# One-hot matrices of a graph kernel: a comparison with a scalar a partition for each tile, in place of one comparison of two broadcast tensors

## The chip, the cores and the metric

The kernel runs on one core of a Trainium2 chip. The metric is device time in microseconds (us) of one execution; the time of the kernel before is the median of three runs.

## What is computed

The input is a graph of 6250 nodes with 256 features each and 206250 edges, sorted by destination node, each with one of 8 relation types. The block adds three things to the node features: a graph network of three layers, a mixer with attention and a feed-forward part, and a mixture of 8 experts. What matters here is the graph network. Each of its layers is, in the reference:

```python
def _rgcn_layer(x, W, root, bias, src, dst, seg):
    agg = jax.ops.segment_sum(x[src], seg, num_segments=N_REL * N_NODES)
    agg = agg.reshape(N_REL, N_NODES, -1)
    return jnp.einsum('rnd,rde->ne', agg, W) + x @ root + bias
```

So a node receives, for each of its incoming edges, the features of the edge's source node times the weight matrix of the edge's relation, summed over the edges. All arithmetic is fp32.

## The kernel before, in words

**Tables.** The kernel turns the order of the layer round: it first multiplies every node's features by all 8 relation matrices and stores the result in HBM as a table of 6250 x 8 rows of 256 numbers (`table[l]`, one for each layer l). An edge then needs one row of that table, that of its source and its relation, and the sum over edges is all that is left.

**Tiles, chunks, windows.** The edges are cut into tiles of 128 (an edge a partition) and chunks of 4 tiles; 403 chunks hold them. The nodes are cut into 50 windows of 125. Because the edges are sorted by destination, a window needs a run of some 8 chunks; a chunk at the border of two windows is used for both.

**Gathers.** GpSimd (POOL) issues one indirect DMA for each tile (L499): it reads 128 row numbers from `gather_idx` in SBUF and fetches 128 rows of the table into one quarter of a slot of `ring`. The ring has 7 slots of one chunk. Before the four gathers of a chunk, POOL waits on the semaphore `slots_free`, which TensorE raises when it has gone past a chunk. That is 1612 gathers a layer and 4836 in all. POOL does nothing else while the layers run. Sync (SP) waits for the landed chunks in their order and counts them on `chunks_ready` (L428, L433).

**One-hots.** `targets` in SBUF holds the destination node of each edge: column t has the 128 destinations of tile t. VectorE (DVE) keeps the 125 node numbers of the window in `nodes_now`, the same row in every partition, made by `set_nodes` (L940), a tensor_scalar which adds a scalar of each partition to 125 columns. For each tile it makes the matrix of 128 edges x 125 nodes that has a 1 where the edge ends at the node. The helper `onehots` does so for several tiles in one instruction (L933), by comparing two tensors that are both read with broadcasting: the destinations, repeated along the nodes, and the node numbers, repeated along the tiles.

**Sum.** TensorE multiplies the one-hot of a tile, as stationary matrix, with the gathered rows and adds up a window's tiles in PSUM (`ps_out`, L1303). Then VectorE takes the sum out of PSUM and adds the base (`summing`, L982).

**Order.** Each window has six static units (`unit`), a chunk each, with the last of them for the border chunk, and before that last one a loop over the chunks that remain (`more_units`). A static unit makes four one-hots of a chunk into one of two buffers `onehot`, 500 columns, once the chunk has landed and TensorE has used the buffer (`onehot_used`). A unit of the loop makes twice two one-hots, into two buffers `onehot_more` of 250 columns, each when TensorE has used it (`more_used`). Other work of the window lies between the units on VectorE and TensorE in a fixed order: in layer 1 the products for the next table and the projections of the mixer, in layer 2 also its feed-forward part, in layer 3 the experts.

**Between layers.** POOL begins a layer's gathers when the whole table of that layer is stored.

The lines that the change touches are L932 to L935 and the two calls, L959 and L971.

Of the kernel before, what the change touches and what calls it, by code (L numbers as in the profile page):

```python
# [26 lines left out]
WIN = 125  # L27
WIN_A = 112
TILE = 128
TILES = 4  # L30
RING = 7
STATIC = 6
HALF = 2


def gps_program(nc, t):
    nodes, D = t["x"].shape
# [34 lines left out]
    with ExitStack() as ctx:  # L72
        ctx.enter_context(nc.allow_non_contiguous_dma(reason="a few vectors go to a feature a partition"))

        def sb(name, shape, dt=FP32):
            return ctx.enter_context(nc.sbuf_tensor(name, shape, dt))

        def sem(name):
            return ctx.enter_context(nc.semaphore(name))
# [12 lines left out]
        targets = sb("targets", [128, TB * 128])  # L92
        ring = sb("ring", [128, RING * TILES * D])
        onehot = [sb(f"onehot{i}", [128, TILES, WIN]) for i in range(2)]
        onehot_more = [sb(f"onehot_more{i}", [128, HALF, WIN]) for i in range(2)]
        nodes_now = [sb(f"nodes_now{i}", [128, WIN]) for i in range(2)]
# [148 lines left out]
        onehot_ready = sem("onehot_ready")  # L245
        onehot_used = sem("onehot_used")
        more_ready = [sem(f"more_ready{i}") for i in range(2)]
# [54 lines left out]
        def apart(eng):  # L302


            eng.sem_inc(waits_apart, 1)
# [10 lines left out]
        def read_int(eng, at, top):  # L316
            ap = bounds[0:1, bass.ds(at, 1)] if not isinstance(at, int) else bounds[0:1, at:at + 1]
            return eng.value_load(ap, min_val=0, max_val=top)
# [447 lines left out]
        def _(dve):  # L766
# [162 lines left out]
            def whole_number(reg, top):  # L929
                return dve.snap(reg, min_val=0, max_val=top)  # L930

            def onehots(out, n, nodes, col, count):  # L932
                return nc.vector.tensor_tensor(  # L933
                    out, targets[:, bass.ds(col, count)].unsqueeze(2).broadcast_to([128, count, n]),
                    nodes.unsqueeze(1).broadcast_to([128, count, n]), ALU.is_equal)  # L935

            def set_nodes(l, w):

# [4 lines left out]
            def unit(l, w, i):  # L943

                if i == STATIC - 1:
                    more_units(l, w)
                k = (l * NW + w) * STATIC + i
                if i == STATIC - 1:
                    pos = dve.snap(read_int(dve, LAST + w, LAST_TOP))
                    dve.reg_mov(start, pos)  # L950
                else:
                    pos = dve.snap(whole_number(start, LAST_TOP) + i)
                dve.wait_ge(chunks_ready, pos + landed)
                col = dve.snap((pos % UNITS) * TILES)
                if k >= 2:
                    dve.wait_ge(onehot_used, k - 1)
                if i == 0:
                    dve.wait_ge(nodes_set, l * NW + w + 1)
                onehots(onehot[i % 2][:, :, :], WIN, nodes_now[w % 2][:, :], col, TILES).then_inc(onehot_ready, 1)  # L959

            def more_units(l, w):

                first = dve.snap(whole_number(start, LAST_TOP) + (STATIC - 1))
                with dve.Fori(first, dve.snap(first + read_int(dve, MORE + w, UNITS))) as pos:
                    n = whole_number(done, MORE_TOP)
                    dve.wait_ge(chunks_ready, pos + landed)
                    col = dve.snap((pos % UNITS) * TILES)
                    for h in range(2):
                        dve.wait_ge(more_used[h], n)
                        apart(dve)  # L970
                        onehots(onehot_more[h][:, :, :], WIN, nodes_now[w % 2][:, :],  # L971
                                dve.snap(col + h * HALF), HALF).then_inc(more_ready[h], 1)
                    dve.reg_mov(done, dve.snap(n + 1))

            def summing(l, w):
# [9 lines left out]
            def layer(l, body, tail):  # L985

                nonlocal landed
                landed = dve.snap(passes * (l * CHUNKS) + 1)
                dve.reg_mov(start, 0)
                set_nodes(l, 0)  # L990
                for w in range(NW):
                    prev = window(w - 1) if w else None
                    unit(l, w, 0)
                    unit(l, w, 1)
                    if prev:
                        summing(l, w - 1)
                    set_nodes(l, w + 1)
                    body(window(w), prev, lambda i: unit(l, w, i))
                summing(l, NW - 1)
                with dve.Fori(0, passes) as _:  # L1000
                    dve.sem_inc(slots_free, 1)
                tail(window(NW - 1))
# [37 lines left out]
            for c in range(K):  # L1040
                last = nc.vector.tensor_tensor(
                    kexp[:, :, c * QK:(c + 1) * QK],
                    qk_all[:, :, QK:2 * QK].rearrange("p (w c) j -> p w c j", c=K)[:, :, c, :],
                    kb[:, c, :].unsqueeze(1).broadcast_to([WIN, NW, QK]), ALU.subtract)
# [564 lines left out]
```

## Time and profile before

| what | us |
|---|---|
| median of three runs | 6747.53 (6746.42 to 6752.94) |
| the profiled execution, its own time | 6755.5 |
| its span, first to last instruction | 6753.8 |

A profile is of one execution. PE is TensorE's matmuls, DVE is VectorE, ACT is ScalarE, POOL is GpSimd, SP is Sync; a q behind the name means the instruction queue of the engine. "Busy" is time in which an instruction ran. "Idle before" is the time that an engine stood still ahead of an operation, followed by what released it; "issue" is a wait for nothing that the profile shows. Lines are those of the kernel, and a helper's instructions all carry the helper's line.

### The profile page before, as it was taken

To read this page: it belongs to the slowest core of one execution; us is meant where nothing else is said; L and a number is where in the kernel's file an instruction comes from. 1 tells how busy PE (TensorE), PEld (TensorE's weight loads), DVE (VectorE), ACT (ScalarE), POOL (GpSimd) and SP (SyncE) were. 2 spreads that over 40 slices of the span, in tenths; PEclk is the share of its full clock that TensorE was granted. 3 is DMA by queue.
4 is the path that set the end of the run, shared out by engine and by line. 5 is a ranking of instruction groups with operands and counts; after the bars stand their busy time and mean duration, and the time that the engine had idled before them with its cause. 6 is when DMAs were issued, how large, how long until landed. Compare 5 with 4: busy or idle time off the path is not lost.

```text
span 6753.8 us, 83553 instructions
## 1 busy us (share of the span) xinstructions
PE 5453.7 (81%) x23059; PEld 4018.0 (59%) x23059; DVE 2047.0 (30%) x5553; ACT 1065.9 (16%) x2754; POOL 4759.3 (70%) x4909
## 2 busy tenths in 40 slices
PE   7977777777777778888888888886888888888888
PEld 3445555555555545666666666664667777666666
DVE  3321111111221223333233323332444444444444
ACT  2211111111111111111111111110222222222222
POOL 0047777777777757777777777775777777777774
PEclk9998888888988889999999999998999999999999
DMA  6554444444444444445444444444333333333332
GB/s 189 167 152 133 133 138 136 133 134 134 134 134 134 134 130 128 148 142 146 143 142 142 142 142 142 143 142 131 113 112 112 113 112 113 112 113 112 112 114 76
DMA packets 363708, 888.56 MB, mean 132 GB/s; under 512 B 96222, under 2 KB 189232, under 8 KB 344590
## 3 DMA queue, kind: packets, MB, share of 16 engines
q0 software_dynamic: 232128, 634.17, 31.9%
q10 hardware_dynamic: 112236, 241.44, 12.5%
q1 hardware_dynamic: 18976, 8.37, 0.5%
q8 instruction: 191, 3.13, 0.2%
q14 instruction: 177, 1.45, 0.1%
HBM read 698.03 MB, written 185.61 MB: 131 GB/s over the span
## 4 chain that ended last, share of the span: by engine, by line
POOL 42%; PE 29%; issue 15%; DMA 9%; DVE 2%; DVEq 1%; ACTq 1%; POOLq 1%; ACT 0%; SPq 0%
POOL ring L499 42%; PE ps_out L1303 11%; DMA ring<-table,gather_idx 8%; PE ps_y L1275 7%; PE ps_tr L1452 2%; PE ps_y L1520 2%; PE ps_c L1275 1%; PE ps_b L1275 1%; PE ps_c L1440 1%; DVE onehot L933 1%; PE ps_b L1440 1%; PE ps_c L1531 1%; PE ps_b L1531 1%; DMA xn_scratch<-xn_in 1%; PE ps_b L1376 0%
## 5 line engine op out<-in xcount | busy, mean ns | idle before, releaser
L499 POOL DMA_INDIRECT ring<-table,gather_idx x4836 | 4714.8, 975 | 1558.6 <-issue 1509.5
L1303 PE MATMUL ps_out<-ring,onehot 128*125 x7200 | 1984.3, 426 | 943.0 <-DVE onehot L933 942.5
L1303 PEld LDWEIGHTS ps_out<-ring,onehot 128*125 128x125 f32 x7200 | 1439.0, 209 | 1360.0 <-issue 1142.8
L933 DVE TENSOR_TENSOR onehot<-targets,nodes_now 128x500 f32<-128x500 f32 x900 | 603.3, 679 | 1856.7 <-SPq L428 1707.2
L1303 PE MATMUL ps_out<-ring,onehot_more 128*125 x3720 | 940.7, 397 | 224.5 <-DVE onehot_more L933 187.0
L1275 PE MATMUL ps_y<-W,hT 128*125 128x512 f32 (+1 forms) x2400 | 1031.6, 570 | 2.6 <-ACT hT L539 2.6
L1303 PEld LDWEIGHTS ps_out<-ring,onehot_more 128*125 128x125 f32 x3720 | 681.0, 192 | 451.1 <-issue 362.7
L1275 PEld LDWEIGHTS ps_y<-W,hT 128*125 128x125 f32 x2400 | 456.7, 195 | 413.6 <-issue 381.7
L933 DVE TENSOR_TENSOR onehot_more<-targets,nodes_now 128x250 f32<-128x250 f32 x930 | 374.3, 420 | 897.3 <-PE ps_out L1303 541.6
L515 ACT COPY y_stage<-ps_y 125x512 f32<-125x512 f32 x350 | 205.0, 586 | 2153.3 <-PE ps_y L1275 2148.4
L1520 PE MATMUL ps_y<-hT,big 128*128 128x125 f32 x3200 | 429.8, 284 | 0.0
L1520 PEld LDWEIGHTS ps_y<-hT,big 128*128 128x128 f32 x3200 | 412.7, 199 | 27.8 <-issue 16.7
L774 DVE COPY y_stage<-ps_y 125x512 f32<-125x512 f32 x150 | 103.8, 692 | 835.0 <-PE ps_y L1275 811.9
L745 ACT ACTIVATE gT<-ps_y,b1e 128x125 f32<-128x125 f32 x800 | 245.2, 363 | 649.9 <-PE ps_y L1520 648.8
L474 POOL TENSOR_TENSOR rstd<-mv,neg_half 125x1 f32<-125x1 f32 x50 | 33.0, 659 | 357.1 <-DVE mv L894 357.1
L539 ACT ACTIVATE hT<-ps_tr 128x250 f32<-128x250 f32 x200 | 74.9, 375 | 1050.8 <-DVE r L1169 824.3
L1531 PE MATMUL ps_b<-big,gT 128*125 128x256 f32 x800 | 222.3, 403 | 0.3 <-ACT gT L745 0.3
L1531 PE MATMUL ps_c<-big,gT 128*125 128x256 f32 x800 | 202.7, 387 | 0.0
L1452 PE MATMUL ps_tr<-W,gT 128*125 128x256 f32 x800 | 185.8, 385 | 0.0
L1531 PEld LDWEIGHTS ps_b<-big,gT 128*125 128x125 f32 x800 | 161.4, 203 | 28.5 <-ACT gT L745 0.6
L1440 PE MATMUL ps_b<-xhatT,W 128*128 128x125 f32 x800 | 125.3, 322 | 57.2 <-ACT xhatT L679 57.2
L1452 PEld LDWEIGHTS ps_tr<-W,gT 128*125 128x125 f32 x800 | 146.1, 187 | 36.6 <-issue 16.8
(190 smaller groups left out, 3128.9 us busy)
## 6 DMA issues: line engine op xcount, KB each, us to landing
table<-y_stage ACTq DMA_DIRECT2D x150, 896.0 KB
ring<-table,gather_idx POOLq DMA_INDIRECT x4836
table<-y_stage ACTq DMA_DIRECT2D x150, 104.0 KB
xn_in<-xn_scratch ACTq DMA_DIRECT2D x100, 125.0 KB
base<-y_stage ACTq DMA_DIRECT2D x100, 125.0 KB
base_in<-base ACTq DMA_DIRECT2D x100, 125.0 KB
x_in<-in_x_dram ACTq DMA_DIRECT2D x76, 125.0 KB
xn_scratch<-xn_in ACTq DMA_DIRECT2D x50, 125.0 KB
```

Source lines behind the costliest of these rows:

```text
L499: nc.gpsimd.indirect_dma_start(ring[:, c * D:(c + 1) * D], None, table[l], bass.IndirectOffsetOnAxis(ap=gather_idx[:, tile:tile + 1].bitca ...
L515: nc.scalar.copy(y_stage[parity][:, b * 2 * D:(b + 1) * 2 * D], BANK[phase][b][0:WIN, 0:2 * D]).then_inc(y_evac_act, 1)
L539: nc.scalar.activation(hT[parity][:, :, :], ps_tr[:, 0:K * WIN].rearrange("p (k n) -> p k n", k=K), function).then_inc(hT_ready, 1)
L745: last = nc.scalar.activation(gT[:, (e % GB) * K + f, :], ps_y[e % 2][:, f * WIN:(f + 1) * WIN], ACT.Gelu, bias=b1e[:, e, f:f + 1])
L774: nc.vector.tensor_copy(y_stage[parity][:, 2 * D:4 * D], BANK[phase][1][0:WIN, 0:2 * D]).then_inc(y_evac_dve, 1)
L933: return nc.vector.tensor_tensor(out, targets[:, bass.ds(col, count)].unsqueeze(2).broadcast_to([128, count, n]), nodes.unsqueeze(1).broad ...
L1275: last = nc.tensor.matmul(BANK[phase][b][0:WIN, 0:n], hT[parity][:, k, :], W[:, k, b * 2 * D:b * 2 * D + n], start=(k == 0), stop=(k == K ...
L1303: return nc.tensor.matmul(ps_out[w % 2][0:WIN, 0:D], lhsT, ring[:, bass.ds(slot + j * D, D)], start=first, stop=last)
L1440: last = nc.tensor.matmul(bank[:, (j % 4) * WIN:(j % 4 + 1) * WIN], W1[:, k, j * 128:(j + 1) * 128], xhatT[:, k, :], start=(k == 0), stop= ...
L1452: last = nc.tensor.matmul(ps_tr[0:WIN, D:2 * D], gT[:, j, :], W2[:, j, :], start=(j == 0), stop=(j == FJ - 1))
L1520: last = nc.tensor.matmul(ps_y[e % 2][:, f * WIN:(f + 1) * WIN], w1e[:, e, k, f * 128:(f + 1) * 128], hT[parity][:, k, :], start=(k == 0), ...
L1531: last = nc.tensor.matmul((ps_b, ps_c)[e // 2 % 2][0:WIN, e % 2 * D:(e % 2 + 1) * D], gT[:, (e % GB) * K + f, :], w2e[:, e, f, :], start=( ...
```

## The change

Instead of one instruction for all tiles of a buffer, `onehots` issues one for each tile. It is a tensor_scalar: one tensor, the 125 node numbers, is compared with a scalar of each partition, the column of `targets` of that tile. The three-dimensional output is written a tile at a time. The function returns the last of the instructions, and the semaphore that TensorE waits for is raised by that one. The argument n goes. The calls pass the buffers themselves.

```diff
-            def onehots(out, n, nodes, col, count):
-                return nc.vector.tensor_tensor(
-                    out, targets[:, bass.ds(col, count)].unsqueeze(2).broadcast_to([128, count, n]),
-                    nodes.unsqueeze(1).broadcast_to([128, count, n]), ALU.is_equal)
+            def onehots(out, nodes, col, count):
+                for j in range(count):
+                    last = nc.vector.tensor_scalar(out[:, j, :], nodes, targets[:, bass.ds(col + j, 1)], None, ALU.is_equal)
+                return last
...
-                onehots(onehot[i % 2][:, :, :], WIN, nodes_now[w % 2][:, :], col, TILES).then_inc(onehot_ready, 1)
+                onehots(onehot[i % 2], nodes_now[w % 2][:, :], col, TILES).then_inc(onehot_ready, 1)
...
-                        onehots(onehot_more[h][:, :, :], WIN, nodes_now[w % 2][:, :],
-                                dve.snap(col + h * HALF), HALF).then_inc(more_ready[h], 1)
+                        onehots(onehot_more[h], nodes_now[w % 2][:, :], col + h * HALF, HALF).then_inc(more_ready[h], 1)
```

## Rows read from the trace of the kernel before

In rows 6 the columns are: the stretch, its length, then busy us (and instructions) of PE, PEld, DVE, ACT, POOL, then the granted clock, the DMA share and GB/s.

**Rows 1.** The page's head: span and busy time of each engine.
```profile
span 6753.8 us, 83553 instructions
PE 5453.7 (81%) x23059; PEld 4018.0 (59%) x23059; DVE 2047.0 (30%) x5553; ACT 1065.9 (16%) x2754; POOL 4759.3 (70%) x4909
```

**Rows 2.** The chain that ended last, by line, the page's part 4.
```profile
POOL ring L499 42%; PE ps_out L1303 11%; DMA ring<-table,gather_idx 8%; PE ps_y L1275 7%; PE ps_tr L1452 2%; PE ps_y L1520 2%; PE ps_c L1275 1%; PE ps_b L1275 1%; PE ps_c L1440 1%; DVE onehot L933 1%; PE ps_b L1440 1%; PE ps_c L1531 1%; PE ps_b L1531 1%; DMA xn_scratch<-xn_in 1%; PE ps_b L1376 0%
```

**Rows 3.** Waits of POOL: who waited for whom, us, times, longest.
```profile
POOL ring L499 <- issue: 1509.5, 4675, 44.2
...
POOL ring L499 <- PE ps_out L1303: 49.1, 161, 0.3
```

**Rows 4.** Timeline, POOL and VectorE, layer 1: start us, us, what [idle before].
```profile
1519.58 0.95 POOL L499 DMA_INDIRECT ring<-table,gather_idx  x1 [0.30 <-issue]
...
1520.83 0.95 POOL L499 DMA_INDIRECT ring<-table,gather_idx  x1 [0.30 <-issue]
...
1521.96 0.67 DVE L933 TENSOR_TENSOR onehot<-targets,nodes_now 128x500 f32<-128x500 f32 x1
1522.09 1.37 POOL L499 DMA_INDIRECT ring<-table,gather_idx  x1 [0.31 <-issue]
...
1523.76 0.95 POOL L499 DMA_INDIRECT ring<-table,gather_idx  x1 [0.30 <-issue]
```

**Rows 5.** Costliest groups, the page's part 5: busy us, mean ns | idle before.
```profile
L499 POOL DMA_INDIRECT ring<-table,gather_idx x4836 | 4714.8, 975 | 1558.6 <-issue 1509.5
...
L933 DVE TENSOR_TENSOR onehot<-targets,nodes_now 128x500 f32<-128x500 f32 x900 | 603.3, 679 | 1856.7 <-SPq L428 1707.2
...
L933 DVE TENSOR_TENSOR onehot_more<-targets,nodes_now 128x250 f32<-128x250 f32 x930 | 374.3, 420 | 897.3 <-PE ps_out L1303 541.6
```

**Rows 6.** Busy time by stretch, first to last gather of each layer.
```profile
424.00:2485.00 2061.00, 1528.39 (x5678) 1090.18 (x5678) 404.55 (x848) 230.97 (x544) 1568.81 (x1612) 0.89 0.46 134
2522.00:4591.00 2069.00, 1764.81 (x7377) 1277.55 (x7376) 628.44 (x1688) 268.90 (x786) 1576.94 (x1612) 0.94 0.49 143
4634.00:6695.00 2061.00, 1693.79 (x8636) 1413.73 (x8636) 833.50 (x2488) 431.14 (x1153) 1569.08 (x1612) 0.94 0.39 114
```
**Rows 7.** The instructions of L499: duration ns min/median/max, first and last start.
```profile
L499 POOL DMA_INDIRECT ring<-table,gather_idx x4836: 942/949/2204, 424.5 to 6693.9; - x194
```

**Rows 8.** Groups of VectorE in the first layer's stretch, by shape.
```profile
L933 DVE TENSOR_TENSOR onehot<-targets,nodes_now 128x500 f32<-128x500 f32 x299 | 202.8, 678 | 910.3 <-SPq L428 877.2 <-PE ps_out L1303 29.4 <-issue 3.5
L933 DVE TENSOR_TENSOR onehot_more<-targets,nodes_now 128x250 f32<-128x250 f32 x304 | 122.5, 420 | 228.1 <-PE ps_out L1303 131.3 <-SPq L428 62.6 <-issue 33.7
...
L940 DVE TENSOR_SCALAR nodes_now<-iota_win,win_base 128x125 f32<-128x125 f32 x49 | 13.6, 278 | 0.0
```

**Rows 9.** Groups of VectorE over the whole span, by shape.
```profile
L1156 DVE TENSOR_SCALAR pick<-iota_e,top_idx,small 125x8 f32<-125x8 f32 x100 | 24.4, 295 | 1.8
...
L1090 DVE TENSOR_TENSOR r<-r,mix_bc 125x256 f32<-125x256 f32 x50 | 21.3, 425 | 1.7
...
L1088 DVE SCALAR_TENSOR_TENSOR r<-fx,x_in 125x256 f32<-125x256 f32 x50 | 20.9, 418 | 0.0
...
L903 DVE TENSOR_SCALAR xn_in<-x_in,mv,rstd 125x256 f32<-125x256 f32 x26 | 10.7, 412 | 2.0 <-DMA xn_scratch<-xn_in 1.7 <-issue 0.3
```

**Rows 10.** Timeline, POOL and VectorE: a gather begins during nodes_now.
```profile
1298.09 0.42 DVE L982 TENSOR_TENSOR h_sum<-ps_out,bias_bc 125x256 f32<-125x256 f32 x1
1298.42 0.28 DVE L940 TENSOR_SCALAR nodes_now<-iota_win,win_base 128x125 f32<-128x125 f32 x1
1298.53 0.99 POOL L499 DMA_INDIRECT ring<-table,gather_idx  x1 [0.31 <-issue]
```

**Rows 11.** Timeline, POOL and VectorE: another such place, in layer 2.
```profile
2947.93 0.34 DVE L940 TENSOR_SCALAR nodes_now<-iota_win,win_base 128x125 f32<-128x125 f32 x1
2948.01 0.95 POOL L499 DMA_INDIRECT ring<-table,gather_idx  x1 [0.30 <-issue]
```

**Rows 12.** VectorE's register operations of L933: count, min/median/max ns.
```profile
L933 DVEq FUSED_REGOPS  x1830: 65/99/145, 434.5 to 6704.9; - x183
```

## Prediction

> **What bounds the kernel now.** I read the busy shares first, then the costliest groups, then the waits of the one engine that stood out, then a piece of the timeline. The shares say PE 81%, POOL 70%, DVE 30% [rows 1], and the chain that ended last runs 42% through one POOL line, the gathers of L499 [rows 2]. PE is busier than POOL, yet PE is not what sets the pace. POOL's own waits show it: between gathers it idles 1509.5 us in 4675 pieces put down to issue, and 49.1 us in 161 pieces put down to PE's matmuls, none of these longer than 0.3 us [rows 3]. That 0.30 us is the step from the end of one gather to the start of the next wherever one looks [rows 4]. The idle time of all gathers, 1558.6 us [rows 5], less the starts of layers 2 and 3 (44.2 us is the longest piece, rows 3; the other is of its size), is 0.305 us a gather, so a slot of the ring was free every time POOL came for one. From the first gather of a layer to its last, each layer lasts 2061 to 2069 us [rows 6], and that is 1612 x (0.949 + 0.305) = 2021 us and some 40 us more. **The time is the sum of POOL's gather steps**, and what makes a gather longer is paid in full.
>
> **What makes a gather longer.** Half of them take 949 ns or less, the slowest 2204 [rows 7]; all together take 4714.8 us [rows 5] and 4836 x 0.949 would be 4589.4. So 125.4 us is lengthening. The timeline shows its cause: a gather that starts while VectorE makes a one-hot takes longer by about what is left of it. The onehot that ran from 1521.96 to 1522.63 met the gather of 1522.09, which took 1.37 us in place of 0.95; the ones before and after took 0.95 [rows 4]. In layer 1 the lengthening is 1568.8 - 1529.8 = 39.0 us [rows 6], and there the two one-hot groups [rows 8] are the only VectorE operations with two inputs in SBUF; the other two-input ones (L777, L982) read PSUM. In layers 2 and 3, with 47.1 and 39.3 us, five others take part (L1078, L1088, L1090, L1118, L1131: 20.9 to 21.3 us each, 105 together [rows 9]). By busy time L933 has (603.3 + 374.3) of 1083 us [rows 5, 9], 90%, so **113 us** of the lengthening is the one-hots'. Three times layer 1's 39.0 would be 117.
>
> **The change, part by part.** Removed: 900 operations of 500 columns and 930 of 250. Added: 900 x 4 + 930 x 2 = 5460 operations of 125 columns with one SBUF tensor and a scalar a partition. The trace has 150 of just that form, the nodes_now of L940, at 278 ns [rows 8].
>
> Gain: the second SBUF input goes, and with it the 113 us. Bounds: none of it, or all 125.4.
>
> New holding: do gathers wait for such a tensor_scalar? In the timeline, the nodes_now of 1298.42 to 1298.70 was 0.11 us old when a gather began, and that gather took 0.99, 40 ns more [rows 10]. The one of 2947.93 was 0.08 us old when a gather began: this gather took its 0.95, and nodes_now itself took 0.34, some 60 ns more [rows 11]. So there is a clash, in either direction, but over a short piece: about 60 ns, which 125 columns take at the pace read from L903 and L1156 (256 columns 412 ns, 8 columns 295: 0.47 ns a column, where the one-hots go at (679 - 420) / 250 = 1.04 [rows 5, 9]). An estimate: 5460 x 0.06 = 328 us of the 6191 us of the three layers [rows 6], so 5.3% of 4836 gathers, 256, meet it, at 40 to 60 ns: 10 to 15 us. I take 13. The bounds are 0 and 30 (twice as many meetings).
>
> These tensor_scalars take half the time a column that the one-hots take [rows 5, 9]. The Trainium skill (VectorE: DVE Perf Modes, Mode 2×_2P) says that a one-tensor operation at such a pace uses both of VectorE's read ports, and (SBUF — State Buffer, Who interferes with whom) that it then locks the pair shared with GpSimd for the whole instruction, the loser blocking fully. By that rule the change swaps one clash for another, and the sum would be rival A's 6681.5 us, by the rows it is 6649.5; the two meetings above speak against "the whole instruction".
>
> VectorE's time: nodes_now starts before its forerunner ends and adds 0.19 us behind it (1298.51 to 1298.70 [rows 10]). Four in a row take 3 x 0.19 + 0.28 = 0.85 us, 0.17 over the 0.68 of now, and two 0.47, 0.05 over 0.42. Together 900 x 0.17 + 930 x 0.05 = 200 us more on an engine busy 30%. Each also needs its column address from a register operation; there is one per one-hot now, 99 ns [rows 12], and it fits beside 0.19 us of work. If it did not, each tensor_scalar would cost 0.1 more. On the path this counts for little while POOL sets the pace: behind a one-hot wait PE's matmuls, behind those the slots. PE idles (2069 - 1765) / 50 = 6.1 us a window in layer 2, where it is busiest [rows 6]. A window gets 6 x 0.17 + 6.2 x 0.05 = 1.3 us more of VectorE, and POOL gets 113 / 150 = 0.75 us faster: 2.1 of 6.1. If that cover were gone, the 1.3 us would be paid 150 times, 200 us. It is bare only where a layer ends: the last onehot and half a dozen half units lie behind the last gather, under 0.17 + 6 x 0.05 = 0.5 us a layer. I take 2 us for three layers. Nothing else moves: the waits, their semaphores and queues stay, the count being given by the last of the four.
>
> **The sum.** The profiled execution took 6755.5 us: -113 + 13 + 2 = -98, so 6657.5. It lies 8.0 above the median of 6747.5; from the median the forecast is **6649.5 us**, 1.45% less. Next to be late are the same gathers, at 1.254 us each; PE comes after, with some 4 us to spare in a window.
>
> **Rivals.** *A, each tensor_scalar holds a gather until it ends.* To price it I check the way of counting on what is there: one-hots fill 977.6 of 6191 us, 15.8%, so 764 gathers start within one, and half of what it takes (0.34 or 0.21, by busy time 0.29) would be 221 us; the trace has 113, or 0.51 of it. The new one-hots fill 900 x 0.85 + 930 x 0.47 = 1202 us, 19.4%, 939 gathers, each held for half of 0.19: 89 x 0.51 = 45 us. Time: 6747.5 - 113 + 45 + 2 = 6681.5. For it: that there is a clash at all [rows 10, 11]. Against: the gather of 1298.53 lost 40 ns where 170 were left, the one of 2948.01 nothing. Chance 0.12.
>
> *B, slower: the four stand as one.* POOL would get no turn between tensor_scalars issued back to back, and wait for the end of the run. The same 939 gathers would wait half a run (0.43 or 0.235, by time 0.36): 338 x 0.51 = 172 us in place of 113, so 6747.5 + 59 + 2 = 6808. It decides from 113 / (939 x 0.51) = 0.24 us a meeting. For it: nothing in the trace shows a gather between two such operations in a row. Against: the 0.08 us at which POOL won in rows 11, with VectorE's work before and after. Chance 0.08.
>
> *C, slower: PE's supply.* Should two register operations stand bare before each tensor_scalar (36.4 a window x 0.2 = 7.3 us, and the 1.3), 8.6 us a window would exceed the 6.1 - 0.75 of layer 2 by 3.2 and the (2061 - 1694) / 50 - 0.75 = 6.6 of layer 3 by 2.0: 260 us, less 113 and with 13 and 2 beside it, 6910. With one bare it stays under. Chance 0.04.
>
> *D, no gain:* something between A and B that eats the 113 us. Chance 0.05, near 6747.
>
> **How the numbers follow.** The forecast keeps 0.71. Its own bounds are all of the lengthening gone and nothing new (6747.5 - 125 = 6622) and 113 less 30 with 5 us at the layers' ends (6670). The range goes from 6622 to 6695, with A in it: 0.71 and 0.12, less a little at both edges, is some 0.8. Within 0.2% (13.5 us, about what a measurement of this kernel can tell from no change) I put D, 0.05; slower are B and C, 0.12; faster the rest, 0.83.
>
> **What would show it.** Right: the gathers' median stays at 949 ns, their busy time falls from 4714.8 to about 4615, the 0.30 us between them stays, and each layer's stretch shortens by some 33 us. L933 shows 5460 operations, four in about 0.85 us, and VectorE's busy time grows by some 200 us. For A or B: busy time of the gathers of 4650 or above 4715, with lengthened ones that end with a tensor_scalar or with the fourth. For C: POOL's wait on PE grows beyond pieces of 0.3 us. The forecast is wrong if the gathers keep more than half of their lengthening, or if POOL begins to wait for slots.

## The result, and the profile after

The changed kernel takes 6680.3 us (median of six runs, 6672.2 to 6683.9), the kernel before 6752.2 us beside it: a ratio of 0.9894, 95% interval 0.9881 to 0.9906. In two later studies the same pair gave 0.9881 (0.9866 to 0.9896) and 0.9876 (0.9861 to 0.9891). So the change saves 72 to 84 us (by the medians), 1.1 to 1.2%, where 98 us were forecast and 6649.5 us named.

The profiled execution of the changed kernel took 6658.1 us. First its head, then its waits of POOL, which answer to [rows 1] and [rows 3]:

```profile
span 6656.3 us, 90813 instructions
PE 5402.8 (81%) x23059; PEld 3978.3 (60%) x23059; DVE 2334.3 (35%) x9183; ACT 1063.1 (16%) x2754; POOL 4655.4 (70%) x4909
```

```profile
POOL ring L499 <- issue: 1515.3, 4691, 45.3
...
POOL ring L499 <- PE ps_out L1302: 44.2, 145, 0.3
```

POOL still waits for nothing but its own 0.30 us step; no piece put down to PE is longer. VectorE is busy 287 us more and POOL 104 us less, and the time follows POOL.

The costliest groups, which answer to [rows 5], and the durations of the gathers (min/median/max), which answer to [rows 7]:

```profile
L499 POOL DMA_INDIRECT ring<-table,gather_idx x4836 | 4610.9, 953 | 1559.5 <-issue 1515.3
...
L934 DVE TENSOR_SCALAR onehot<-nodes_now,targets 128x125 f32<-128x125 f32 x3600 | 813.0, 311 | 1631.2 <-SPq L428 1434.2
...
L934 DVE TENSOR_SCALAR onehot_more<-nodes_now,targets 128x125 f32<-128x125 f32 x1860 | 455.5, 309 | 810.6 <-PE ps_out L1302 523.8
```

```profile
L499 POOL DMA_INDIRECT ring<-table,gather_idx x4836: 942/946/2339, 429.0 to 6595.2; - x194
```

The same number of gathers takes 4610.9 us in place of 4714.8. The idle time before them, 1559.5, is what it was (1558.6). The one-hots are 5460 tensor_scalars of 311 and 309 ns on average.

By stretch, first to last gather of each layer (columns as in [rows 6]):

```profile
429.00:2454.00 2025.00, 1504.50 (x5678) 1076.84 (x5678) 498.85 (x2049) 230.51 (x544) 1533.53 (x1612) 0.90 0.47 136
2491.00:4523.00 2032.00, 1745.08 (x7376) 1258.11 (x7376) 727.28 (x2888) 268.60 (x787) 1539.28 (x1612) 0.96 0.50 146
4567.00:6597.00 2030.00, 1682.40 (x8636) 1405.50 (x8636) 926.30 (x3689) 429.68 (x1153) 1538.04 (x1612) 0.94 0.40 116
```

Each layer's gathers are over 31 to 37 us sooner; VectorE's busy time in the same stretches grew by 93 to 99 us. Between the layers POOL stands still 38.67 and 45.30 us, where it was 37.9 and 44.2:

```profile
2491.96 0.94 POOL L499 DMA_INDIRECT ring<-table,gather_idx  x1 [38.67 <-issue]
...
4567.30 0.94 POOL L499 DMA_INDIRECT ring<-table,gather_idx  x1 [45.30 <-issue]
```

The span fell by 97.5 us, the timed runs by 72. Part of the difference is in the gathers' median: 949 ns in the profile of before, 946 in this one. Three nanoseconds times 4836 are 14.5 us, and the experiments below show that the median moves by 2 ns from one execution to the next in the kernel before. Without it the span fell by 83.

How one-hots and gathers meet now, in two pieces of the timeline (POOL and VectorE; start us, us, what). The first:

```profile
439.16 0.87 DVE L934 TENSOR_SCALAR onehot<-nodes_now,targets 128x125 f32<-128x125 f32 x4 [11.93 <-SPq L428]
439.27 0.98 POOL L499 DMA_INDIRECT ring<-table,gather_idx  x1 [0.30 <-issue]
...
440.56 0.95 POOL L499 DMA_INDIRECT ring<-table,gather_idx  x1 [0.30 <-issue]
...
441.65 0.48 DVE L934 TENSOR_SCALAR onehot<-nodes_now,targets 128x125 f32<-128x125 f32 x2 [1.63 <-SPq L428]
441.81 0.95 POOL L499 DMA_INDIRECT ring<-table,gather_idx  x1 [0.30 <-issue]
```

The gather of 439.27 began 0.11 us into a run of four that lasted to 440.03, with 0.76 us of it left. It lost some 0.03 us. The one of 441.81 began 0.16 us into another run (the stretch shown ends within it, after two of its four) and lost nothing. Compare the gather of 1522.09 before, which lost 0.42 us to one instruction that had 0.54 us left [rows 4]. When the gather of 439.27 began, the single tensor_scalar that it met (0.28 us each) had 0.17 us left; for the gather of 441.81 it was 0.12. So all three lost what was left of the one instruction that they met, less 0.12 to 0.14 us. The second piece:

```profile
1520.35 0.94 POOL L499 DMA_INDIRECT ring<-table,gather_idx  x1 [0.30 <-issue]
1520.79 1.11 DVE L934 TENSOR_SCALAR onehot<-nodes_now,targets 128x125 f32<-128x125 f32 x4 [1.24 <-SPq L428]
1521.60 0.95 POOL L499 DMA_INDIRECT ring<-table,gather_idx  x1 [0.30 <-issue]
...
1522.05 0.87 DVE L934 TENSOR_SCALAR onehot<-nodes_now,targets 128x125 f32<-128x125 f32 x4
```

Here VectorE is the loser: the run that starts 0.44 us after a gather takes 1.11 us, the next one 0.87. The gathers take their 0.94 and 0.95.

### The profile page after: what moved, and what is told of

It reads as the page before. It is cut to its first block, busy times and chain, and to the rows that moved or that the text cites. A ratio compares the mean times of both kernels' runs of the same rounds, so it can differ in the third digit from the quotient of the medians.

```text
span 6656.3 us, 90813 instructions
## 1 busy us (share of the span) xinstructions
PE 5402.8 (81%) x23059; PEld 3978.3 (60%) x23059; DVE 2334.3 (35%) x9183; ACT 1063.1 (16%) x2754; POOL 4655.4 (70%) x4909
## 4 chain that ended last, share of the span: by engine, by line
POOL 39%; PE 30%; issue 16%; DMA 8%; DVE 3%; ACTq 2%; DVEq 1%; ACT 1%; POOLq 0%; SPq 0%
POOL ring L499 39%; PE ps_out L1302 11%; PE ps_y L1274 8%; DMA ring<-table,gather_idx 7%; PE ps_tr L1451 2%; PE ps_y L1519 2%; PE ps_b L1439 1%; DVE onehot L934 1%; PE ps_c L1439 1%; PE ps_b L1274 1%; PE ps_c L1274 1%; PE ps_c L1530 1%; PE ps_b L1530 1%; DMA xn_scratch<-xn_in 1%; ACTq L588 1%
## 5 line engine op out<-in xcount | busy, mean ns | idle before, releaser
L499 POOL DMA_INDIRECT ring<-table,gather_idx x4836 | 4610.9, 953 | 1559.5 <-issue 1515.3
L1302 PE MATMUL ps_out<-ring,onehot 128*125 x7200 | 1937.9, 418 | 848.9 <-DVE onehot L934 822.7
L1302 PEld LDWEIGHTS ps_out<-ring,onehot 128*125 128x125 f32 x7200 | 1413.2, 206 | 1262.2 <-issue 1054.6
L934 DVE TENSOR_SCALAR onehot<-nodes_now,targets 128x125 f32<-128x125 f32 x3600 | 813.0, 311 | 1631.2 <-SPq L428 1434.2
L934 DVE TENSOR_SCALAR onehot_more<-nodes_now,targets 128x125 f32<-128x125 f32 x1860 | 455.5, 309 | 810.6 <-PE ps_out L1302 523.8
L1439 PEld LDWEIGHTS ps_b<-xhatT,W 128*128 128x128 f32 x800 | 129.6, 252 | 132.7 <-ACT xhatT L679 131.3
```

The source lines that it names most:

```text
L499: nc.gpsimd.indirect_dma_start(ring[:, c * D:(c + 1) * D], None, table[l], bass.IndirectOffsetOnAxis(ap=gather_idx[:, tile:tile + 1].bitca ...
L934: last = nc.vector.tensor_scalar(out[:, j, :], nodes, targets[:, bass.ds(col + j, 1)], None, ALU.is_equal)
L1302: return nc.tensor.matmul(ps_out[w % 2][0:WIN, 0:D], lhsT, ring[:, bass.ds(slot + j * D, D)], start=first, stop=last)
L1439: last = nc.tensor.matmul(bank[:, (j % 4) * WIN:(j % 4 + 1) * WIN], W1[:, k, j * 128:(j + 1) * 128], xhatT[:, k, :], start=(k == 0), stop= ...
```

## The experiments

Three groups, each with the kernel before timed on the same chip. The theory: POOL's gather steps are the time, and a gather that begins during an operation with two inputs in SBUF waits for its end. The rivals were A to D of the prediction, of which C (TensorE's supply) and A (a tensor_scalar holds a gather for as long as it lasts) were the ones to tell apart.

**Both kernels once more.** No edit; second profiles, and more times.

> The changed kernel once more, for a second profile and more times. Theory 1 (the time is the sum of POOL's gather steps, and the length of an undisturbed gather differs by some ns between executions): the median of the gathers is not 946 ns again but up to 951, and the profiled execution's time moves by 4.8 us for each ns of that. Theory 2 (the profiled execution is faster than the timed ones for another reason): median 946 ns again, profiled time near 6658 again, timed median near 6680.

> The kernel before once more. Theory 1: an undisturbed gather may take 945 to 951 ns, and the profiled time follows at 4.8 us for each ns. Theory 2: 949 ns again and a time within 5 us of 6755. Either way the lengthening over the median stays near 125 us.

Measured: the changed kernel 6656.4 us, the kernel before 6741.7 and 6739.9 (ratio 1.0005, 0.9996 to 1.0014). The gathers, changed kernel first, then the kernel before (durations min/median/max):

```profile
L499 POOL DMA_INDIRECT ring<-table,gather_idx x4836: 942/946/2467, 427.8 to 6594.6; - x194
```

```profile
L499 POOL DMA_INDIRECT ring<-table,gather_idx x4836: 942/947/2427, 429.9 to 6680.7; - x194
```

Their groups, in the same order (busy us, mean ns | idle before):

```profile
L499 POOL DMA_INDIRECT ring<-table,gather_idx x4836 | 4612.2, 954 | 1558.8 <-issue 1518.2
```

```profile
L499 POOL DMA_INDIRECT ring<-table,gather_idx x4836 | 4695.1, 971 | 1559.9 <-issue 1510.2
```

The gathers of the changed kernel repeat to 1.3 us (4610.9 in its first profile). Neither theory fits it: the median stayed at 946 ns, against theory 1, and the timed median fell from 6680 to 6656 us, against theory 2. What made the first six runs slower than their profile was not seen, since timed runs leave none. In the kernel before the gathers came out 19.6 us lower than in its first profile (4714.8). The median, 947 in place of 949 ns, makes 9.7 of that; the rest is 115 us of lengthening in place of 125, where both theories had it stay. Its profiled time fell by 10.0 us, which looks like the 2 ns of theory 1 alone, but is the 19.6 us less some 10 us by which the rest of the execution was longer (its first gather began at 429.9 us, in place of 424.5).

**The static units alone, the loop alone.** The old helper stays for one of the two calls. The edit for the static units:

```diff
+            def onehots_by_tile(out, nodes, col, count):
+                for j in range(count):
+                    last = nc.vector.tensor_scalar(out[:, j, :], nodes, targets[:, bass.ds(col + j, 1)], None, ALU.is_equal)
+                return last
...
-                onehots(onehot[i % 2][:, :, :], WIN, nodes_now[w % 2][:, :], col, TILES).then_inc(onehot_ready, 1)
+                onehots_by_tile(onehot[i % 2], nodes_now[w % 2][:, :], col, TILES).then_inc(onehot_ready, 1)
```

> Only the static units' one-hots are made tile by tile; the loop's stay one instruction for two tiles. If the gain is what gathers no longer wait for one-hots, the gathers' lengthening falls by the share of the 500-column one-hots, some 85 us of the 113, less some 18 us of new holding: about 65 us of the gathers' busy time, and the ratio is near 0.991. If the gain came from anything that the loop's units do, the ratio is nearer 0.997.

> Only the loop's one-hots are made tile by tile. By the same theory the gathers' busy time falls by some 25 us less 5 of new holding, ratio near 0.997; the two parts together should add up to the whole change, 72 us. By the rival that a longer chain of VectorE and TensorE in the loop costs time, this one is slower than before.

Measured: ratios 0.9908 (0.9895 to 0.9922) and 0.9970 (0.9958 to 0.9982). By the medians, 6675.0 and 6720.9 us beside 6739.9, that is 65 and 19 us, together 84, the whole change being 84 in the same group. The gathers' groups, static units first, then the loop (busy us, mean ns | idle before):

```profile
L499 POOL DMA_INDIRECT ring<-table,gather_idx x4836 | 4631.4, 958 | 1558.2 <-issue 1522.3 <-PE ps_out L1308 36.0
```

```profile
L499 POOL DMA_INDIRECT ring<-table,gather_idx x4836 | 4681.0, 968 | 1557.2 <-issue 1510.5 <-PE ps_out L1307 46.6
```

Beside 4695.1 that is 64 and 14 us less, with the same idle time. The parts add up, and each is worth about what was expected of it.

**One-hots made twice.** In the kernel before and in the changed one, the static units' one-hots are made twice into the same buffer, with a wait between. For the kernel before:

```diff
+        extra_made = sem("extra_made")
...
+                onehots(onehot[i % 2][:, :, :], WIN, nodes_now[w % 2][:, :], col, TILES).then_inc(extra_made, 1)
+                dve.wait_ge(extra_made, k + 1)
                 onehots(onehot[i % 2][:, :, :], WIN, nodes_now[w % 2][:, :], col, TILES).then_inc(onehot_ready, 1)
```

> The kernel before, with each static unit's comparison of two tensors made twice into the same buffer, one after the other. Theory (a gather that comes during such an operation waits for its end, and POOL pays it in full): the gathers' busy time grows by what the 500-column ones cost now, some 80 us, and the time by about as much, ratio 1.012, though VectorE's 900 x 0.7 = 630 us more lie beside POOL. Rival (the cost of one-hots is VectorE's time on the path of TensorE): POOL begins to wait for slots, pieces over 0.3 us in its waits on PE, and the gathers' busy time stays.

> The changed kernel, with each static unit's four tensor_scalars made twice. Theory: holding grows by the 17 us that the static ones cost now, so the time is some 17 us above the changed kernel, ratio to the kernel before near 0.991, although VectorE gets 900 x 0.9 = 810 us more, 5.4 us a window, just what TensorE's idle time in layer 2 can take. Rival C (supply): the added 5.4 us a window are on the path, POOL waits for slots in layers 2 and 3, and the time is 100 us or more above the changed kernel.

Measured: 1.0119 (1.0101 to 1.0137) for the comparisons of two tensors, 0.9895 (0.9880 to 0.9910) for the tensor_scalars. The gathers and POOL's waits on PE, first for the two tensors:

```profile
L500 POOL DMA_INDIRECT ring<-table,gather_idx x4836 | 4781.1, 989 | 1558.8 <-issue 1496.4 <-PE ps_out L1306 62.5
```

```profile
POOL ring L500 <- PE ps_out L1306: 62.5, 205, 0.3
```

and for the tensor_scalars:

```profile
L500 POOL DMA_INDIRECT ring<-table,gather_idx x4836 | 4620.2, 955 | 1566.4 <-issue 1479.0 <-PE ps_out L1305 87.4
```

```profile
POOL ring L500 <- PE ps_out L1305: 87.4, 287, 0.3
```

900 more comparisons of two tensors, of 0.68 us, cost 86 us (4781.1 - 4695.1) in the gathers and 80 in the time (1.19% of 6737). 3600 more tensor_scalars, which kept VectorE busy 808 us more (3142.7 in place of 2334.3), cost 8 us in the gathers (4620.2 beside 4612.0, the mean of the changed kernel's three profiles) and some 10 in the time, 0.9895 beside 0.9881 and 0.9876, where the intervals overlap. C is out: 5.4 us a window were added on VectorE, and POOL's waits on PE stayed at 0.3 us each (one of the 4836 steps was 0.51 us, put down to issue). The holding grew by less than was expected: 8 us where 17 were expected, and nearly 5 of the 8 are a median of 947 in place of 946 ns. Why it grew so little was not tested. The layers' ends are longer too, where VectorE's time lies bare; the second of the two gaps is 51.6 us here, 45.3 to 47.6 in the changed kernel's three profiles:

```profile
4579.62 0.94 POOL L500 DMA_INDIRECT ring<-table,gather_idx  x1 [51.58 <-issue]
```

**Tensor_scalars that also add up each row.** The same comparison, with a sum of each row written to a column that nobody reads:

```diff
+        counts = [sb(f"counts{i}", [128, TILES]) for i in range(4)]
...
-                    last = nc.vector.tensor_scalar(out[:, j, :], nodes, targets[:, bass.ds(col + j, 1)], None, ALU.is_equal)
+                    last = nc.vector.tensor_scalar(out[:, j, :], nodes, targets[:, bass.ds(col + j, 1)], 0.0, ALU.is_equal,
+                                                   ALU.add, accum_out=counts[:, j:j + 1])
...
```

> The changed kernel, with tensor_scalars that also add up each row into a further column (nobody reads it). Theory (the remaining holding, 22 us, and VectorE's longer waits come from tensor_scalar running with two columns at a time through a path that POOL uses too): this form runs at one column at a time, 1.04 ns a column, holds no gather, and the gathers' busy time falls by the 22 us; VectorE takes some 0.13 us more for each, and no longer waits up to 0.25 us in the second half of a gather. The time is then 0 to 22 us below the changed kernel, ratio 0.985 to 0.989, unless the longer units begin to starve TensorE. Rival (what holds a gather is any one-input operation that reads a scalar from SBUF): the holding stays at 22 us or grows.

> The changed kernel, timed beside the form with the row sums on one chip. By the two studies before, ratio to the kernel before 0.988 to 0.9895. Its gathers' median may again be anything from 945 to 950 ns, and the time follows at 4.8 us for each ns.

> The form with the row sums, timed beside the changed kernel. Theory: no gather waits for a one-hot, 22 us less in the gathers' busy time than the changed kernel (of which the longer units give back 2 or 3 where a layer ends), ratio to the kernel before 0.984 to 0.986. If its lead of the first study was the chip's, the two ratios are equal within 0.001.

Measured: 0.9842 (0.9829 to 0.9856), a little under the range expected, and, beside the changed kernel's 0.9876 (0.9861 to 0.9891) on one chip, 0.9849 (0.9836 to 0.9863). It beats both kernels: 6635.5 us, where the changed one takes 6655.5 and the kernel before 6739.2. Its gathers and one-hots (groups, busy us, mean ns | idle before), then the durations of its one-hots in the static units and of its gathers (min/median/max), then the stretch of layer 1 (columns as in [rows 6]):

```profile
L500 POOL DMA_INDIRECT ring<-table,gather_idx x4836 | 4588.7, 949 | 1566.9 <-issue 1514.2 <-PE ps_out L1304 52.7
```

```profile
L935 DVE TENSOR_SCALAR_CACHE_REDUCE onehot<-nodes_now,targets 128x125 f32<-128x125 f32 x3600 | 1016.6, 340 | 1366.7 <-SPq L429 1038.0 <-PE ps_out L1304 185.1 <-issue 78.7
...
L935 DVE DVE_READ_ACCUMULATOR onehot<-nodes_now,targets 128x1 f32 x3600 | 296.9, 82 | 0.7
```

```profile
L935 DVE TENSOR_SCALAR_CACHE_REDUCE onehot<-nodes_now,targets x3600: 329/339/348, 434.4 to 6588.1; 128x125 f32<-128x125 f32 x190
```

```profile
L500 POOL DMA_INDIRECT ring<-table,gather_idx x4836: 942/946/2322, 424.0 to 6575.4; - x194
```

```profile
424.00:2447.00 2023.00, 1507.88 (x5688) 1071.89 (x5689) 608.79 (x3868) 230.88 (x544) 1525.03 (x1612) 0.90 0.47 137
```

The gathers take 4588.7 us, in both profiles of this form, against 4610.9 to 4613.0 in the three of the changed kernel: 22 to 24 us less, with the same median of 946 ns. In layer 1, where the one-hots were the only VectorE operations with two inputs in SBUF, nothing of the lengthening is left: 1525.0 us for 1612 gathers are 946 ns each. And these operations never wait: 329 to 348 ns over 3600 of them, where those of the changed kernel reach from 265 to 534:

```profile
L934 DVE TENSOR_SCALAR onehot<-nodes_now,targets x3600: 265/280/534, 439.2 to 6606.2; 128x125 f32<-128x125 f32 x190
```

So the clash that was left goes, in both directions, with the faster pace of the plain form, though the input, the scalar and the output are the same; whether it is the pace, or something else that the adding-up changes, the runs don't separate. VectorE is busy 332 us more than in the changed kernel (2666.0). Little of that is paid: the two gaps between the layers are 91 and 87 us together in the two profiles of this form, 82 to 84 in the three of the changed kernel.

## Why the prediction was right, and where it was off

**What bounds the kernel: right.** POOL's steps are the time. Seven kernels moved the gathers' busy time between 4588.7 and 4781.1 us; the time went with it, while VectorE's busy time went from 2047 to 3143 us for at most 9 us at the layers' ends.

**The gain, 113 us: right in size.** Counted one by one in the two profiles of the kernel before, the gathers that begin while a one-hot runs lose 111 and 103 us over the median (709 and 700 of them). The form that holds no gather agrees: it stands 126 us of gather time below the first of these profiles and 106 below the second, 112 and 102 over each profile's own median. Most of the gain comes from the 500-column one-hots, as their share of the busy time said.

**The new holding, 13 us: mis-sized.** It is 22 to 24 us, what the form with the row sums takes away. The size of one loss was about right, their number was not. The prediction had 256 meetings at 0.04 to 0.06 us each, from pieces of 60 ns spread at random. Counted in the first profile of the changed kernel, 985 gathers begin while a one-hot runs and 391 of them lose over 0.02 us, 0.065 on the mean, 25 us together. It still lies inside the bounds of 0 and 30.

**How a one-hot holds a gather: the same in both kernels.** The prediction took the tensor_scalar to hold a gather over a short piece of itself, other than a comparison of two tensors. The trace shows no such difference. A held gather loses what is left of the one-hot that it met, less 0.12 to 0.14 us: so did 490 of the 499 that lost over 0.02 us in the kernel before, and 383 of the 391 after. What the change takes away is length: the 500-column one-hot can cost a gather half a microsecond, a tensor_scalar of 0.28 us at most some 0.15. One rival was therefore left untested. The comparison of two tensors, made a tile at a time, would also be short, and it was not run. How much of the gain needs the single input and how much only the shorter instruction stays open; the form with the row sums shows that an instruction with one input can hold nothing at all.

**VectorE's time, 200 us: too low, without cost.** It grew by 287. That POOL also makes VectorE wait stood in [rows 11], but was not put into the sum: a run of four keeps VectorE busy for 0.90 us on the mean (813.0 us for 900 runs), where 0.85 were forecast. The register operation before each was 57 ns (median), less than the 99 that were allowed for, and it stayed hidden.

**The layers' ends, 2 us: too small to see.** The two gaps grew by 0.7 and 1.1 us between the first profiles. But together they are 82.1 and 84.2 us in the two profiles of the kernel before and 82.1 to 84.0 in the three of the changed kernel.

**The sum.** With the holding as measured it is 113 - 23 - 2 = 88 us, against 84 in both later studies and 72 in the first; what the first lacks stays open. The profiled time, 6658.1, came within a microsecond of the 6657.5 that was forecast for it, but by luck, from errors of opposite sign: 10 us more holding than forecast, and 14.5 us less because the gathers' median was 946 ns in that execution and 949 in the one before. That the gathers' 4610.9 us came near the forecast 4615 is owed to the same 14.5. The likeliest time of 6649.5 was 31 us too low beside the first study's median, and 7 beside the later ones', in which the kernel before was 8 us faster than when the forecast was made.

**The rivals.** A gave 6681.5 us, and the first median is 6680.3. That is luck: A wanted 45 us of holding and 22 to 24 are measured, and the first six runs were slower than their own profile by some 22 us that nothing explains. Yet A's mechanism, that a tensor_scalar holds a gather until it ends, is nearer to what happens than the forecast's, but for the last 0.13 us. The meeting that the prediction held against A (0.17 us left, 0.04 lost, [rows 10]) fits the same subtraction. What failed in A is its price: 479 meetings (0.51 of 939) at 0.095 us, where 391 lost 0.065. The Trainium skill's rule (SBUF — State Buffer, Who interferes with whom) that the shared pair is locked for the whole instruction and the loser blocks fully is borne out in that either engine can be the loser. For how long, the measurement decides: the rest of the one-hot less some 0.13 us. The trace can't tell whether the pair comes free before the recorded end, or the gather first needs it some time after its recorded start. B falls by the same rows: a gather that began with 0.76 us of a run left lost 0.03, and of the 391 all but 7 lost less than the one tensor_scalar that they met had left. C falls by the doubled tensor_scalars. D did not come.

## What to carry to other kernels

Where one engine issues the gathers and never waits for buffers, a few per cent may hide in its instructions' spread: compare their mean with their median, and see in the timeline what the long ones run beside. An operation on another engine can then be worth replacing by several that take longer together, if the issuing engine waits less for each; VectorE's 287 us more cost nothing here, and the form that is slowest on VectorE gave the fastest kernel. A profile's agreement with a forecast to a microsecond can be luck: a second profile of the kernel before had 20 us less in the same gathers.

## What the runs showed of the hardware that was not expected

- A gather that begins while a one-hot runs, and is held, loses what is left of the one-hot less 0.12 to 0.14 us, for comparisons of two tensors (490 of 499) and tensor_scalars (383 of 391) alike.
- VectorE waits for POOL too. A run of four tensor_scalars that started 0.44 us into a gather took 1.11 us, the next one 0.87; single ones reach 534 ns where the median is 280. It depends on the place within the gather: of the tensor_scalars that began in its first 0.45 us none took over 0.30 us, of those from 0.45 to 0.70 us 1083 of 1216 did. The comparisons of two tensors didn't wait there: none that began in that piece took over 0.682 us, where the median of 500 columns is 0.679.
- The tensor_scalar that also adds up its row takes 339 ns and 82 for reading the sum, holds no gather (946 ns each in layer 1) and is not held (329 to 348 ns). The Trainium skill (SBUF — State Buffer, Who interferes with whom) names the form that writes out its accumulator as one that doesn't enter the two-port modes; the runs agree.
- The length of an undisturbed gather differs between executions of one kernel: the median was 949 and 947 ns in two profiles of the kernel before. With 4836 gathers in a row, each nanosecond is 4.8 us.
